# Every engine's program forks in the middle by the parity of its core, into two arms with the same instructions

## What was changed

Each engine reads its core's number into a register early in its program, and takes it modulo 2. Later it tests it once, and runs one of two arms, for which the same Python function `rest()` is called twice. No instruction of the kernel's work is changed or put in another order; those behind the fork stand twice in the program. The forks stand, on SyncE, behind the issue of the last load; on GpSimd, behind `own_low()`; on ScalarE, behind `own_high()`; on VectorE, behind `scanned(0, 3)`; on TensorE, behind `hidden_front()`. The diff, cut (the lists in `rest()` are those of before):

```diff
@@ sync @@
+            odd = sp.partition_id() % 2
+            def rest():
+                for p in range(LAST):
+                    ...
+                sp.wait_ge(s_last_stored, 16)
+            with sp.If(odd == 0):
+                rest()
+            with sp.Else():
+                rest()
@@ gpsimd @@
             pool.wait_ge(s_half, 1)
+            odd = pool.partition_id() % 2
             rsqrt(1, 0, X_SETS[0])
...
             own_low()
+            def rest():
+                mixed_low(0, 0)
...
+            with pool.If(odd == 0):
+                rest()
+            with pool.Else():
+                rest()
@@ scalar @@
             act.wait_ge(s_half, 1)
             load_table(ACT.Silu)
+            odd = act.partition_id() % 2
             act.wait_ge(s_lead_in, 16)
...
             own_high()
+            def rest():
+                load_table(ACT.Sigmoid)
+                gate_planes(0, (0,))
...
+            with act.If(odd == 0):
+                rest()
+            with act.Else():
+                rest()
@@ vector @@
+            odd = dve.partition_id() % 2
             dve.wait_ge(s_lead_in, 16)
...
             scanned(0, 3)
+            def rest():
+                driven(1, 0)
+                carried()
...
+            with dve.If(odd == 0):
+                rest()
+            with dve.Else():
+                rest()
@@ tensor @@
             keep_busy(bank[0], 11)
+            odd = pe.partition_id() % 2
             modulation()
...
             hidden_front()
+            def rest():
+                gate_plane(1, 0)
+                hidden_plane(1, 0)
...
+            with pe.If(odd == 0):
+                rest()
+            with pe.Else():
+                rest()
```

More of the change, by code:

```diff
@@ L293, in _ @@
                 load_weight(n)
[L294 to L298, removed]
+            odd = sp.partition_id() % 2
+            def rest():
+                for p in range(LAST):
+                    sp.wait_ge(s_out, p + 1)
+                    sp.dma_start(out_d[:, part_cols(p)], result[:, part_cols(p)]).then_inc(s_stored, 16)
+                sp.wait_ge(s_stored, 16 * LAST)
+                sp.wait_ge(s_last_stored, 16)
[3 more added lines that the diff above has]
+                rest()
         @block.gpsimd
@@ L349, in _ @@
             own_low()
[L350 to L362, removed]
+            def rest():
+                mixed_low(0, 0)
+                mixed_low(0, 1)
+                mixed_low(0, 2)
+                mixed_low(0, 3)
+                rsqrt(2, 0, PARTS[0])
+                mixed_low(1, 0)
+                mixed_low(1, 2)
+                rsqrt(3, 0, PARTS[0])
+                mixed_low(1, 3)
+                rsqrt(2, 1, PARTS[1])
+                rsqrt(2, 2, PARTS[2])
+                rsqrt(3, 1, PARTS[1])
+                rsqrt(3, 2, PARTS[2])
+            with pool.If(odd == 0):
+                rest()
+            with pool.Else():
+                rest()
         @block.scalar
@@ L492, in _ @@
             own_high()
[L493 to L547, removed]
+            def rest():
+                load_table(ACT.Sigmoid)
+                gate_planes(0, (0,))
+                gate_planes(0, (1,))
+                gate_planes(0, (2,))
+                gate_planes(0, (3,))
+                split_hi("up0")
+                split_hi("up1")
+                output_weight_high()
+                gate_planes(1, (0,))
+                gate_planes(1, (1,))
+                mixed_high(0, 0)
+                gate_planes(1, (2,))
+                gate_planes(1, (3,))
+                mixed_high(0, 1)
+                mixed_high(0, 2)
+                gate_planes(2, (0,))
+                gate_planes(2, (1,))
+                mixed_high(0, 3)
+                gate_planes(2, (2,))
+                mixed_high(1, 1)
+                gate_planes(2, (3,))
+                gate_planes(3, (0,))
+                mixed_high(1, 0)
+                gate_planes(3, (1,))
+                mixed_high(1, 2)
+                gate_planes(3, (2,))
+                turned2(0)
+                gate_planes(3, (3,))
+                mixed_high(1, 3)
+                attended_high(0)
+                load_table(ACT.Gelu)
+                expanded(0, (0,))
+                expanded(0, (1,))
+                folded_weight()
+                last_residual1()
+                turned2(1)
+                expanded(0, (2,))
+                expanded(0, (3,))
+                turned2(2)
+                attended_high(1)
+                contracted()
+                attended_high(2)
+                expanded(1, (0,))
+                expanded(1, (1,))
+                expanded(1, (2,))
+                expanded(1, (3,))
+                next_gelu(0)
+                expanded(2, (0,))
+                expanded(2, (1,))
+                expanded(2, (2,))
+                expanded(2, (3,))
+                next_gelu(1)
+                next_gelu(2)
+                act.wait_ge(s_out, len(PARTS))
+                nc.scalar.dma_start(out_d[:, part_cols(LAST)], result[:, part_cols(LAST)]).then_inc(s_last_stored, 16)
@@ L810, in _ @@
             scanned(0, 3)
[L811 to L885, removed]
+            def rest():
+                driven(1, 0)
+                carried()
+                scanned(1, 0)
+                split_lo("wo", wo_gated)
+                summed(0, 0)
+                driven(1, 1)
+                scanned(1, 1)
+                next_bias_column()
+                driven(1, 2)
+                summed(0, 1)
+                scanned(1, 2)
+                summed(0, 2)
+                driven(1, 3)
+                scanned(1, 3)
+                summed(0, 3)
+                driven(2, 0)
+                scanned(2, 0)
+                driven(2, 1)
+                summed(1, 0)
+                scanned(2, 1)
+                residual1(0)
+                summed(1, 1)
+                stats2(0)
+                moments2(0)
+                driven(2, 2)
+                variance2(0)
+                centred2(0)
+                mixed_low(1, 1)
+                scanned(2, 2)
+                modulated2(0)
+                stats3(0)
+                summed(1, 2)
+                driven(2, 3)
+                driven(3, 0)
+                moments3(0)
+                scanned(2, 3)
+                scanned(3, 0)
+                driven(3, 1)
+                variance3(0)
+                summed(1, 3)
+                scanned(3, 1)
+                summed(2, 0)
+                summed(2, 1)
+                driven(3, 2)
+                attended(0)
+                scanned(3, 2)
+                driven(3, 3)
+                summed(2, 2)
+                scanned(3, 3)
+                residual1(1)
+                summed(2, 3)
+                stats2(1)
+                attended_low(0)
+                moments2(1)
+                variance2(1)
+                stats2(2)
+                centred2(1)
+                moments2(2)
+                variance2(2)
+                modulated2(1)
+                centred2(2)
+                stats3(1)
+                moments3(1)
+                modulated2(2)
+                variance3(1)
+                stats3(2)
+                moments3(2)
+                variance3(2)
+                attended(1)
+                attended(2)
+                attended_low(1)
+                attended_low(2)
+                residual2(0)
+                residual2(1)
+                residual2(2)
@@ L1194, in _ @@
             hidden_front()
[L1195 to L1273, removed]
-            contract(1, range(2, 3))
-            contract(1, range(3, 4))
-            contract(2, range(0, 1))
-            contract(2, range(1, 2))
@@ L1278, in _ @@
-            contract(2, range(2, 3))
-            contract(2, range(3, 4))
-            turn_x1(1)
-            turn_x1(2)
+            def rest():
+                gate_plane(1, 0)
+                hidden_plane(1, 0)
+                gate_plane(1, 1)
+                next_bias_product()
+                hidden_plane(1, 1)
+                gate_plane(1, 2)
+                hidden_plane(1, 2)
+                gate_plane(1, 3)
+                hidden_plane(1, 3)
+                gate_plane(2, 0)
+                gate_plane(2, 1)
+                gate_plane(2, 2)
+                output_high(0, 0)
+                hidden_plane(2, 0)
+                output_low(0, 0)
+                hidden_plane(2, 1)
+                output_high(0, 1)
+                output_low(0, 1)
+                output_high(0, 2)
+                output_low(0, 2)
+                output_high(0, 3)
+                output_low(0, 3)
+                hidden_plane(2, 2)
+                gate_plane(2, 3)
+                gate_plane(3, 0)
+                gate_plane(3, 1)
+                hidden_plane(2, 3)
+                hidden_plane(3, 0)
+                turn_h2(0)
+                gate_plane(3, 2)
+                hidden_plane(3, 1)
+                gate_plane(3, 3)
```

(55 more changed lines are left out.)

## What the kernel has to compute

```python
def _L0_attn_ref(x, W1, b1, W2, b2, Wz, bz, Wh, bh, Wo, bo):
    x_in = silu(x @ W1 + b1)                 # 128 -> 512
    x_skip = silu(x @ W2 + b2)
    z = sigmoid(x_in @ Wz + bz)              # 512 -> 512
    b = z * (x_in @ Wh + bh)
    h = scan(h = (1 - z) * h + b)            # along the tokens
    return (x_skip + h) @ Wo + bo            # 512 -> 128
def _L0_ffn_ref(x, ...):
    x_attn = layernorm(x, ln_g, ln_b) @ attn_w + attn_b + x
    h = gelu(x_attn @ w1[e] + b1[e])         # expert e by position
    return gelu((h @ w2[e] + b2[e]) @ next_w + next_b)
# x: (4, 1024, 128), c: (4, 128)
sa, ca, ga, sb, cb, gb = (silu(c) @ wmod).reshape(4, 6, 1, -1).swapaxes(0, 1)
# ga, gb: kept at least 0.25 away from zero
x = x + ga * _L0_attn_ref(layernorm(x) * (1 + ca) + sa, ...)
x = x + gb * _L0_ffn_ref(layernorm(x) * (1 + cb) + sb, ...)
return x
```

## The kernel as it stood

| | |
|---|---|
| time, median of 3 runs | 80.28 us (80.16 to 80.92) |
| profiled execution, span of its slowest core | 78.9 us (cores 78.1 to 78.9) |
| TensorE, matmuls | busy 73.5 us, 93% |
| VectorE | busy 55.4 us, 70% |
| ScalarE | busy 47.2 us, 60% |
| GpSimd | busy 21.3 us, 27% |
| granted TensorE clock, all cores | 1.000 |

### Its profile

How to read it: one execution, slowest core, us unless ns; L and a number is a source line. 1 busy time by engine, 2 the same in 40 slices (tenths; PEclk the granted TensorE clock), 3 DMA queues, 4 the chain that set the end, 5 groups by cost and what they waited for, 6 DMA issues and landing times.

```text
span 78.9 us, 2011 instructions; the slowest of 8 cores (78.1 to 78.9 us)
## 1 busy us (share of the span) xinstructions
PE 73.5 (93%) x599; PEld 50.5 (64%) x599; DVE 55.4 (70%) x156; ACT 47.2 (60%) x106; POOL 21.3 (27%) x36
## 2 busy tenths in 40 slices
PE   4995898999999999999999999999999999999960
PEld 1342353446454444454468988999999998978940
DVE  0038692999979985019999996786999989863330
ACT  3311729994330989999964324674093707967940
POOL 5006541954100000993000005063042240550000
PEclk9999999999999999999999999999999999999999
DMA  0797689999700000000000000000000000000012
GB/s 0 234 144 250 126 258 321 342 321 288 290 7 0 0 0 4 0 0 0 0 8 0 0 0 0 0 8 0 4 0 8 0 4 0 0 8 0 4 67 67
DMA packets 3034, 5.45 MB, mean 69 GB/s; under 512 B 336, under 2 KB 976, under 8 KB 3024
## 3 DMA queue, kind: packets, MB, share of 16 engines
q1 hardware_dynamic: 2880, 5.26, 22.6%
q10 hardware_dynamic: 144, 0.07, 0.3%
HBM read 5.06 MB, written 0.26 MB: 68 GB/s over the span
## 4 chain that ended last, share of the span: by engine, by line
PE 84%; DMA 5%; DVE 3%; issue 2%; ACT 2%; DVEq 0%; ACTq 0%
PE bank L891 16%; PE bank L895 16%; PE bank L892 16%; PE bank L957 9%; DMA lead_sb<-lead 5%; PE bank L1125 5%; PE bank L961 4%; PE bank L1017 2%; PE bank L1057 1%; PE bank L1107 1%; PE bank L914 1%; PE bank L1090 1%; PE bank L905 1%; PE bank L1098 1%; PE bank L1037 1%
## 5 line engine op out<-in xcount | busy, mean ns | idle before, releaser
L895 PE MATMUL bank<-xin_lo,wh_hi 128*128 128x128 f16 (+2 forms) x64 | 16.1, 272 | 0.0
L892 PE MATMUL bank<-xin_hi,wh_lo 128*128 128x128 f16 (+2 forms) x64 | 16.1, 272 | 0.0
L891 PE MATMUL bank<-xin_hi,wh_hi 128*128 128x128 f16 (+2 forms) x64 | 16.1, 272 | 0.0
L620 DVE SCALAR_TENSOR_TENSOR bb<-bank,bh,z 128x128 f32<-128x128 f32 (+2 forms) x16 | 7.5, 472 | 6.3 <-PE bank L895 6.3
L423 ACT ACTIVATE z<-bank,lead_sb 128x128 f32<-128x128 f32 (+2 forms) x16 | 7.6, 475 | 6.4 <-PE bank L895 4.9
L312 POOL TENSOR_TENSOR rstd<-var_eps,minus_half 128x2 f32<-128x2 f32 (+1 forms) x10 | 6.9, 694 | 15.8 <-DVE var_eps L576 15.8
L892 PE MATMUL bank<-xin_hi,wz_lo 128*128 128x128 f16 (+1 forms) x48 | 9.9, 237 | 0.0
L895 PE MATMUL bank<-xin_lo,wz_hi 128*128 128x128 f16 (+1 forms) x48 | 9.9, 237 | 0.0
L891 PE MATMUL bank<-xin_hi,wz_hi 128*128 128x128 f16 (+1 forms) x48 | 9.9, 237 | 0.0
L324 POOL TENSOR_TENSOR s_lo<-wh_raw,s_hi 128x256 f16<-128x256 f32 (+1 forms) x7 | 4.4, 633 | 17.5 <-ACT s_hi L436 17.5
L891 PEld LDWEIGHTS bank<-xin_hi,wh_hi 128*128 128x128 f16 x64 | 6.3, 99 | 2.0 <-issue 0.2
(11 more groups left out here) (142 smaller groups left out, 170.4 us busy)
## 6 DMA issues: line engine op xcount, KB each, us to landing
wz_raw<-wz SPq DMA_DIRECT2D x4, 256.0 KB, 6.2
wh_raw<-wh SPq DMA_DIRECT2D x2, 512.0 KB, 9.8
w_raw<-w SPq DMA_DIRECT2D x2, 256.0 KB, 5.5
up_raw<-up SPq DMA_DIRECT2D x2, 256.0 KB, 10.2
dn_raw<-dn SPq DMA_DIRECT2D x2, 256.0 KB, 10.1
mid_sb<-mid SPq DMA_DIRECT2D x1, 384.0 KB, 7.8
lead_sb<-lead SPq DMA_DIRECT2D x1, 272.0 KB, 4.1
lead_sb<-own SPq DMA_DIRECT2D x1, 256.0 KB, 5.8
```

Source lines behind the costliest of these rows:

```text
L620: nc.vector.scalar_tensor_tensor(out=bb[:, j, at], in0=hidden_bank(grp, j), scalar=bh64[:, j:j + 1], in1=z[:, j, at], op0=ALU.add, op1=ALU ...
L891: nc.tensor.matmul(psum, w_hi[n][:, block, w_cols], v_hi, start=first, stop=False)
L892: nc.tensor.matmul(psum, w_lo[n][:, block, w_cols], v_hi, start=False, stop=False)
L895: return nc.tensor.matmul(psum, w_hi[n][:, block, w_cols], v_lo, start=False, stop=final)
```

## Timing with the edit

The kernel now needs 1.1% more time.

The forked kernel takes 81.16 us (median of 12 runs), the kernel before 80.28 us (median of 12): ratio 1.0106, 95% interval 1.0077 to 1.0134. It is 0.88 us slower, less than half of the 2.1 us that were forecast.

A forecast was written before the change was run, and what follows sets the result against it. The prediction took TensorE, whose matmuls run back to back across its fork, to bound the kernel. It summed 80.3 + 2.6 (code fetch) - 0.5 (queued matmuls) = 82.4 us, range 80.6 to 84.8.

The forecast's parts named there:

- the 2.1 us that were forecast: At TensorE's fork: 2.6 us of fetch less 0.5 us covered by its queue, added to 80.3 us.
- a few matmuls: At TensorE's fork: its queue should already hold some matmuls at 0.22 us each, say 0.5 us, hiding part of the fetch.
- The strongest counter-case: TensorE's queue holds 12 matmuls or more, 2.6 us, covering the whole fetch: 80.5 us; chance of within 1% 0.17.
- the sum: Whole kernel: 80.3 + 2.6 - 0.5 = 82.4 us, the time before plus fetch less queue cover.
- 2.6 us: At a jump to unfetched code: 1.6 us of latency plus about 1.0 us of data, an estimate.
- The 1.0 us for the data: In the jump's fetch: time of one 16 KB instruction packet, from 0.4% of 16 engines' 78.9 us.
- The other engines' slack: At ScalarE's and VectorE's forks: about 2.4 us free and over 1 us hidden by the scan; delays overlap with TensorE's.
- 2.4 us of it between two gate activations: On ScalarE: free time between its last gate activation, starting at 38.44, and group 1's first at 42.04.
- the jump at the end: At the kernel's end: one jump per engine, lying beside the 1.6 us of the last store.

## Looking back

### Why the prediction was right about the cause and wrong about the size

- **The cause.** The kernel got slower by 0.88 us because TensorE, which sets the pace, stood still for 1.29 us on every odd core until the code behind its jump had come. The forecast was that odd cores jump over a whole arm to code that isn't loaded, and that TensorE, which waits for nobody there, passes the stall on to the end. That held. In the changed kernel TensorE stands still for 1.29 us (mean of the four odd cores, 1.20 to 1.46; extra time from start to start) between the last 512-column matmul and the first of group 1, even cores not at all, and from there on a core takes as long as before (38.4 against 38.5 us). With TensorE alone forked and the test turned round, the hole moved to the even cores and the kernel took 81.47 us; with every engine but TensorE forked it took 80.57 us, and the kernel before took 80.24 beside them. With TensorE's arms cut to 12 matmuls there was no hole and no further instruction packet, and the kernel took 80.33 us.
- **The step that failed: what TensorE's queue hides.** The prediction took off "a few matmuls", 0.5 us, without a row that shows it. The instruction packet of the jump started to move 1.6 us before TensorE ran dry, on all four odd cores, so that much at least was queued: 7 to 8 matmuls of 0.216 us. With TensorE's fork alone and 48 matmuls later, in a stage where a matmul takes 0.109 us, the cover fell to 0.6 to 0.8 us, the hole grew to 2.12 us and the kernel took 82.37 us. The strongest counter-case, a queue of a dozen matmuls, was nearer to the truth than the sum.
- **The fetch was sized too low.** 2.6 us were put together from the landing of a small store and the time of an instruction packet. It took 2.5 to 3.1 us from the packet's start to the first matmul behind the jump, in three kernels and at two places, and 2.9 us in the mean of the forked kernel; counted from the branch it is about 3.0 us, an estimate from the holes at the two places. The 1.0 us for the data was about right (the packet takes 0.9 to 1.4 us); what was short is the rest, 1.6 to 1.7 us behind the packet's end alone. The error of 0.3 us went the other way and hid part of the first. So 2.9 - 1.6 = 1.3 us in the place of 2.6 - 0.5 = 2.1 us. The Trainium skill, "Runtime: NRT & Kernel Launch", section "Instruction fetch mechanics", says that instructions are refilled in blocks of 16 KiB and that a taken branch out of the loaded blocks waits for a DMA fetch. The trace agrees for TensorE: 7 packets for 0.11 MB, and a stall only with long arms. The packets of the other instruction queue are of 8 KB (8 for 0.07 MB).
- **A stall of 1.29 us became 0.88 us of time.** The metric is the slowest core. Before, that was the worst of eight cores that differ by chance (mean span 78.20, slowest 78.65 us, 0.45 apart); afterwards it is the worst of the four late ones (79.36 and 79.64, 0.28 apart). The late cores rose by 1.16 us and the slowest by 0.99. The prediction added its stall to the time of the slowest core as if the same cores were drawn from. The two steps that are left, from 1.29 to 1.16 us and from 0.99 to 0.88, are of 0.1 us each, and no run explains them.
- **The other engines' slack held.** VectorE stood idle for 1.5 to 1.7 us behind its own fork on odd cores. With only TensorE's fork taken out that stall was still there, TensorE waited for nobody in group 1, and odd cores lasted 78.18 us against 78.20. ScalarE's fork left no gap at all ahead of its table load, so its slack was not needed. The prediction counted 2.4 us of it between two gate activations, but casts of weights run there, too, and only 1.32 us is idle.
- **The end was not hidden by the last store.** The prediction laid the jump at the end beside the store and counted nothing. Cores that run through the first arm and then jump over the second lasted 0.60 to 0.76 us longer in every kernel with long arms; with only TensorE forked, too (78.96 against 78.20 us). The span of such a core ended 2.3 to 3.0 us after its last store was issued instead of 1.9. Of this, 0.2 to 0.9 us is the store itself: it landed 1.8 to 2.5 us after its issue, against 1.6 us in every core of the kernel before. An instruction packet started within 0.8 us of its issue on each of these cores, and on no core of the kernel before. In the kernel with TensorE's fork 48 matmuls later even the odd cores, which make no jump at the end, have such a packet, and their store landed after 2.2 to 2.3 us. The store completes in 16 parts: on core 1 there 15 of them came within 1.60 us and the last after 2.33. That fits a packet and a part of the store that share one of the 16 DMA engines, but no run took the packet away, so this is not shown. From the landing to the end of the span it is 0.3 us on cores without the jump and 0.4 to 0.6 on those with it. That rest of 0.1 to 0.3 us may be the wait for the code behind the jump; this isn't shown either. The loss didn't show in the forked kernel only because the odd cores were later still; with all engines but TensorE forked it is what is left, 0.3 us of time with an interval that touches zero.

### What to carry to other kernels

A branch costs by whether its target's code is there: 12 matmuls ahead it was free, and a whole arm ahead it took 3 us, less what the engine still had queued. This cover is a count of instructions, so put a long jump where the queued ones are long or where the engine waits anyway. Price it only on the engine without slack, and look for instruction packets beside the last store: the cores that had one there ended 0.4 to 1.1 us later behind its issue. When a change delays some of the cores, compare means by core before the slowest core: the maximum over eight hides part of a delay of four.

### What was not expected of the hardware

- TensorE's sequencer ran at least 1.6 us ahead of the engine in back-to-back 512-column matmuls (1.4 to 1.5 us with only TensorE forked) and 0.6 to 0.8 us in 256-column ones, 5 to 8 matmuls with their weight loads. The Trainium skill, "Advanced Engine Details and Errata", section "Engine Queue Depths", gives TensorE 64 entries. The trace shows a smaller lead here, some 10 to 16 instructions, and the measurement decides what a jump can count on.
- The packet of the fetch took 0.9 to 1.4 us, and behind its end 1.6 to 1.7 us passed to the first matmul, on all twelve cores that jumped over a long arm of TensorE, in three kernels. VectorE restarted 1.9 to 2.1 us after the start of its packet, which is half as large (43.36 to 45.48 us on core 1). What fills the time behind a packet isn't shown.
- Late in every even core VectorE paused for 0.42 us with "issue" between its last two products, in the changed kernel and with all but TensorE forked; these two products ran without a gap before. What it waited for isn't shown.
